# A window-attention and stream-mixing kernel: mixing coefficients moved to rows by 32x128 row tiles in four PSUM banks

### What is the reference?

```python
def _L0_ffn_ref(x, W_res, W_pre, W_post, H_res_base, H_pre_base, H_post_base, gate, W_branch):
    # n = 4 streams of C = 128; x here is the layer-normalised input
    x_norm = x * jax.lax.rsqrt(jnp.mean(x * x, axis=-1, keepdims=True) + RMS_EPS)
    H_res_logits = (x_norm @ W_res.T).reshape(B, T, n, n) + H_res_base
    ...
    H_res = sinkhorn_log(H_res_logits)         # 50 iterations, tau = 0.1
    H_pre = jax.nn.softmax(H_pre_logits, axis=-1)
    H_post = jax.nn.softmax(H_post_logits, axis=-1)
    g = jax.nn.sigmoid(gate)[0]
    H_res = (1.0 - g) * I + g * H_res
    x_streams = x.reshape(B, T, n, C)
    x_pre = jnp.einsum('btnc,btn->btc', x_streams, H_pre)
    y = x_pre @ W_branch
    x_mixed = jnp.einsum('btij,btjc->btic', H_res, x_streams)
    y_distributed = jnp.einsum('btc,btn->btnc', y, H_post)
    return (x_mixed + y_distributed).reshape(B, T, nC)
x = x + jnp.tanh(g_ffn[0]) * _L0_ffn_ref(_layernorm(x, axis=-1), ...)
```

### What was edited?

The deviations no longer go into `h_tok` on VectorE. GpSimd writes them, with zeros beside the diagonal, into a part of `logit` that is free by then, and TensorE accumulates them with the coefficients in PSUM. The move to rows takes only the 32 tokens of a row tile as contraction, so weights are 32x128 in place of 128x128, and the four row tiles write four PSUM banks instead of quarters of one. The banks are those of the Sinkhorn sums and reciprocals, so TensorE waits for the last multiplies. The copy to `h_row` is split in two: the first two pairs, then the rest. The last iteration stands behind the loop (8 iterations a turn, 6 turns, in place of 7 and 7), and its last half has no sums.

```diff
-UNROLL = 7
-assert (ITERS - 1) % UNROLL == 0
+UNROLL = 8
+assert (ITERS - 2) % UNROLL == 0
...
-        o_ps = pb("o_ps", [P, 2, 512])
-        a_ps = pb("a_ps", [P, 512])
-        b_ps = pb("b_ps", [P, 512])
+        banks = pb("banks", [P, 4, 512])
+        o_ps, a_ps, b_ps = banks[:, 0:2], banks[:, 2], banks[:, 3]
+        h_ps = banks[:, :, 0:PAIRS * NS].rearrange("p t (a k) -> p t a k", k=NS)
+        diag_tok = logit[:, :, 0:NS * NS].rearrange("p a (j k) -> p a j k", j=NS)
...
+                def rows_of_tokens(src, first):
+
+                    for j in range(NS):
+                        for t in range(QT):
+                            r, c0 = slice(t * TR, (t + 1) * TR), t * P + NS - 1 - j
+                            mm = pe.matmul(h_ps[:, t], pick_sb[r, c0:c0 + P], src[r, :, j, :],
+                                           start=first and j == 0, stop=not first and j == NS - 1, skip_group_check=True)
+                    return mm
...
+                pe.wait_ge(diag_rdy, 1)
+                pe.wait_ge(u_ev, PAIRS)
+                for k in range(STREAMS):
+                    pe.wait_ge(red[k], HALVES)
+                    pe.wait_ge(mul[k], HALVES)
+                rows_of_tokens(diag_tok, True)
                 pe.wait_ge(vec_b, VB["h"])
-                to_rows(h_tok, NS, b_ps, h_mv)
+                rows_of_tokens(h_tok, False).then_inc(h_mv, 1)
                 run_mix(pe, rows_mixed, 4)
...
-                with v.Fori(0, (ITERS - 1) // UNROLL) as i:
-                    for it in range(UNROLL):
-
-                        for half, over, sum_other in ((0, over_j, sum_cols), (1, over_i, sum_rows)):
-                            n = i * (2 * UNROLL) + (it * 2 + half)
-                            scale(0, n, over)
-                            scale(1, n, over)
+                def halves_of(it, last):
+
+                    for half, over, sum_other in ((0, over_j, sum_cols), (1, over_i, sum_rows)):
+                        n = it * 2 + half
+                        more = not (last and half == 1)
+                        scale(0, n, over)
+                        scale(1, n, over)
+                        if more:
                             v.wait_ge(mul[0], n + 1)
                             sum_other(0)
                             v.wait_ge(mul[1], n + 1)
                             sum_other(1)
-                            scale(2, n, over)
+                        scale(2, n, over)
+                        if more:
                             v.wait_ge(mul[2], n + 1)
                             sum_other(2)
 
+                with v.Fori(0, (ITERS - 2) // UNROLL) as i:
+                    for it in range(UNROLL):
+                        halves_of(i * UNROLL + it, False)
+                halves_of(ITERS - 2, True)
...
-                dg = h_tok[:].rearrange("p a j k -> p a (j k)")[:, :, 0:NS * NS:NS + 1]
-                last(v.tensor_tensor(dg, dg, diag.unsqueeze(2).broadcast_to([P, PAIRS, NS]), ALU.add))
...
                         if s.at(-4).exists():
                             v.wait_ge(hx_mm, s.p - 3)
+                        if s.fixed and s.p == 2:
+                            v.wait_ge(h_row_rdy, 2)
                         v.tensor_tensor(h_bd[s.c % 4][:], tok_mask, own_token(h_row, s), ALU.mult).then_inc(h_rdy[0], 1)
...
                 a.wait_ge(h_mv, 1)
-                a.copy(flat(h_row), b_ps[:, 0:QT * PAIRS * NS]).then_inc(h_row_rdy, 1)
+                a.copy(h_row[:, :, 0:2], h_ps[:, :, 0:2]).then_inc(h_row_rdy, 1)
+                a.copy(h_row[:, :, 2:PAIRS], h_ps[:, :, 2:PAIRS]).then_inc(h_row_rdy, 1)
...
+                pool.wait_ge(vec_b, VB["g"])
+                pool.memset(diag_tok, 0.0).then_inc(diag_0, 1)
+                pool.wait_ge(diag_0, 1)
+                dg = logit[:, :, 0:NS * NS:NS + 1]
+                pool.tensor_copy(dg, tok[:, 6, :].unsqueeze(2).broadcast_to([P, PAIRS, NS])).then_inc(diag_rdy, 1)
                 pool.wait_ge(g_row_rdy, 1)
...
+                        if s.fixed and s.p == 3:
+                            pool.wait_ge(h_row_rdy, 2)
```

More of the change, by code:

```diff
@@ L206, in build @@
         s_ps = [pb(f"s_ps{k}", [P, BANKS * GT * V, KW]) for k in range(NG)]
-        o_ps = pb("o_ps", [P, 2, 512])
-        a_ps = pb("a_ps", [P, 512])
-        b_ps = pb("b_ps", [P, 512])
+        banks = pb("banks", [P, 4, 512])
+        o_ps, a_ps, b_ps = banks[:, 0:2], banks[:, 2], banks[:, 3]
+        h_ps = banks[:, :, 0:PAIRS * NS].rearrange("p t (a k) -> p t a k", k=NS)
+        diag_tok = logit[:, :, 0:NS * NS].rearrange("p a (j k) -> p a j k", j=NS)
         l_ps = a_ps[:, 0:NLOG]
         sums_k, lns_k, recs = ([t[:, c * 64:c * 64 + PAIRS * NS].rearrange("p (a n) -> p a n", n=NS)
-                                for t in (o_ps[:, 0], o_ps[:, 1], b_ps[:])] for c in range(3))
+                                for t in (o_ps[:, 0], o_ps[:, 1], b_ps)] for c in range(3))
         m_ps = [s_ps[k // BANKS][:, (k % BANKS) * GT * V:(k % BANKS + 1) * GT * V].rearrange("p a k -> p (a k)")
@@ L239, in build @@
         u_mm, u_ev = sem("u_mm"), sem("u_ev")
+        diag_0, diag_rdy = sem("diag_0"), sem("diag_rdy")
         g_rdy, gz_mm, gz_ev, y_rdy = sem("g_rdy"), sem("gz_mm"), sem("gz_ev"), sem("y_rdy")
@@ L525, in pair @@
                         pe.wait_ge(v_ev, s1.p + 1)
-                        pe.matmul(b_ps[:], w5_sb[:, 1, :], ctx_in[s1.b][:], start=True, stop=True).then_inc(k_mm, 1)
+                        pe.matmul(b_ps, w5_sb[:, 1, :], ctx_in[s1.b][:], start=True, stop=True).then_inc(k_mm, 1)
                     if second.at(-1).exists():
@@ L689, in pair @@
                         settle(v)
-                        v.scalar_tensor_tensor(x2[m2.b][:], b_ps[:], gains[:, 0:1], x_res[m2.b][:],
+                        v.scalar_tensor_tensor(x2[m2.b][:], b_ps, gains[:, 0:1], x_res[m2.b][:],
                                                ALU.mult, ALU.add).then_inc(x2_rdy, 1)
@@ L926, in pair @@
                         settle(a)
-                        a.activation(v_sb[s1.b][:, PAD:PAD + T], b_ps[:], ACT.Identity,
+                        a.activation(v_sb[s1.b][:, PAD:PAD + T], b_ps, ACT.Identity,
                                      bias=small_sb[:, C_BV:C_BV + 1]).then_inc(v_ev, 1)
@@ L939, in pair @@
                         settle(a)
-                        a.copy(q_sb[s1.b], a_ps[:]).then_inc(q_ev, 1)
+                        a.copy(q_sb[s1.b], a_ps).then_inc(q_ev, 1)
                     if s1.exists():
@@ L947, in pair @@
                         for h in range(V):
-                            ins = a.activation(k_bd[s1.b][:, h, PAD:PAD + T], b_ps[:], ACT.Identity,
+                            ins = a.activation(k_bd[s1.b][:, h, PAD:PAD + T], b_ps, ACT.Identity,
                                                scale=head_mask[:, h:h + 1], bias=bk_head[:, h:h + 1])
@@ L963, in pair @@
                         settle(a)
-                        a.copy(xr_t[m2.b][:], a_ps[:]).then_inc(xt_ev, 1)
+                        a.copy(xr_t[m2.b][:], a_ps).then_inc(xt_ev, 1)
                     if s.fixed and s.p == PAIRS + 1:
@@ L1033, in copy_mixed @@
                         a.wait_ge(gz_mm, n - 3)
-                    a.copy(mix_t[n % 4][:], a_ps[:]).then_inc(u_ev, 1)
+                    a.copy(mix_t[n % 4][:], a_ps).then_inc(u_ev, 1)
                 def copy_branch(n):
@@ L1140, in _ @@
                 run_mix(pool, row_coefficients, 4)
-VB = {"w": 10, "z_sub": 18, "gates_sub": 20, "row_sum": 21, "col_sub": 24, "col_sum": 27, "col_ln": 30, "g": 32, "h": 34}
+VB = {"w": 10, "z_sub": 18, "gates_sub": 20, "row_sum": 21, "col_sub": 24, "col_sum": 27, "col_ln": 30, "g": 32, "h": 33}
 def kernel(**inputs):
```

### What does the profiler show before the change?

How to read it: one execution, slowest core, us unless ns; L and a number is a source line. 1 busy time by engine, 2 the same in 40 slices (tenths; PEclk the granted TensorE clock), 3 DMA queues, 4 the chain that set the end, 5 groups by cost and what they waited for, 6 DMA issues and landing times.

```text
span 403.8 us, 14568 instructions
## 1 busy us (share of the span) xinstructions
PE 261.2 (65%) x5216; PEld 189.4 (47%) x5216; DVE 326.8 (81%) x897; ACT 219.9 (54%) x921; POOL 196.8 (49%) x324
## 2 busy tenths in 40 slices
PE   1276878888888888888887662605455554401794
PEld 0043545556465555556455442605455554301794
DVE  4547988888898988889788526997888888999595
ACT  3325466555755566555653312676777777777200
POOL 4435776678666786678745420004344444100162
PEclk9999999999999999999999855555878887555999
DMA  6033445534553354444333005900000000000058
GB/s 216 22 116 69 130 125 150 141 88 125 151 147 100 107 154 145 142 107 119 113 101 98 28 27 175 268 2 0 0 1 0 2 0 0 1 0 2 0 156 261
DMA packets 27866, 36.20 MB, mean 90 GB/s; under 512 B 4768, under 2 KB 13216, under 8 KB 27808
## 3 DMA queue, kind: packets, MB, share of 16 engines
q1 hardware_dynamic: 27808, 35.39, 31.0%
HBM read 17.65 MB, written 8.39 MB: 64 GB/s over the span
## 4 chain that ended last, share of the span: by engine, by line
DVE 37%; issue 19%; POOL 17%; ACT 14%; PE 9%; POOLq 1%; DVEq 1%; DMA 1%; ACTq 0%; SPq 0%
DVE m L823 9%; POOL q_bd L1093 7%; DVE negmax L655 6%; DVE o_ps L817 5%; PE s_ps L595 4%; DVE b_ps L817 3%; DVE stats L699 2%; DVE prob L660 2%; POOL z_all L1064 2%; POOL x_res L1104 2%; ACT v_sb L927 2%; ACT prob L893 2%; PE b_ps L541 2%; DVE x L690 2%; DVE o_ps L814 2%
## 5 line engine op out<-in xcount | busy, mean ns | idle before, releaser
L577 PE MATMUL a_ps<-gbd,xr_all 128*128 128x128 f32 x128 | 26.3, 371 | 47.3 <-ACT xn L1034 17.7
L677 DVE STREAM_TRANSPOSE prob_t<-prob 128x1024 f32<-128x1024 f32 x32 | 39.9, 1246 | 17.8 <-ACT prob L893 17.8
L1093 POOL TENSOR_SCALAR q_bd<-z_all,small_sb,consts_sb 128x512 f32<-128x512 f32 x64 | 48.4, 771 | 8.1 <-ACT z_all L940 8.1
L893 ACT ACTIVATE prob<-prob 128x1024 f32<-128x1024 f32 x32 | 33.9, 1059 | 33.6 <-DVE prob L660 33.6
L1064 POOL TENSOR_TENSOR z_all<-o_all,rden 128x512 f32<-128x512 f32 x32 | 34.0, 1061 | 25.7 <-ACT rden L906 25.7
L577 PEld LDWEIGHTS a_ps<-gbd,xr_all 128*128 128x128 f32 x128 | 22.8, 268 | 50.4 <-POOL gbd L1112 45.0
L660 DVE TENSOR_TENSOR prob<-s_ps,negmax 128x1024 f32<-128x1024 f32 x32 | 39.2, 1225 | 5.8 <-DVE negmax L655 5.5
L823 DVE TENSOR_TENSOR m<-m,o_ps 128x80 f32<-128x80 f32 x196 | 37.1, 231 | 8.1 <-ACT o_ps L1017 7.4
L655 DVE TENSOR_REDUCE negmax<-s_ps 128x32 f32<-128x1024 f32 x32 | 38.4, 1199 | 6.4 <-PE s_ps L456 6.4
L474 PE MATMUL o_ps<-v_bd,prob_t 128*32 128x68 f32 x2048 | 37.7, 224 | 4.4 <-issue 2.4
L456 PEld LDWEIGHTS s_ps<-k_bd,q_bd 64*64 64x64 f32 x2048 | 33.5, 137 | 14.0 <-issue 14.0
(11 more groups left out here) (136 smaller groups left out, 679.6 us busy)
## 6 DMA issues: line engine op xcount, KB each, us to landing
v_bd<-v_t SPq DMA_DIRECT2D x64, 72.2 KB, 2.2
x_in<-x SPq DMA_DIRECT2D x16, 256.0 KB, 3.4
ctx_in<-ctx SPq DMA_DIRECT2D x16, 256.0 KB, 3.0
x_res<-x SPq DMA_DIRECT2D x16, 256.0 KB, 3.8
xn_scratch<-xn SPq DMA_DIRECT2D x16, 256.0 KB, 2.6
out<-z_all SPq DMA_DIRECT2D x16, 256.0 KB, 2.7
v_bd<-v_t SPq DMA_DIRECT2D x64, 36.1 KB, 2.2
v_bd<-v_t SPq DMA_DIRECT2D x64, 34.0 KB, 2.2
```

The lines of the kernel that those rows point to most:

```text
L577: mm = pe.matmul(a_ps[:, c], row(xr_all, s)[:, c], gbd[s.b][:, t].rearrange("p a i -> p (a i)"), start=True, stop=True)
L677: v.transpose(prob_t[n.b][:].rearrange("p j e h u t -> p (j e h u t)"), prob[n.b][:].rearrange("p a k -> p (a k)")).then_inc(tr, 1)
L893: a.activation(prob[n.b][:], prob[n.b][:], ACT.Exp, scale=SCALE).then_inc(ex, 1)
L1093: ins = pool.tensor_scalar(q_bd[s1.b][:, :, k, :], q_sb[s1.b].rearrange("p (a t) -> p a t", t=TB), small_sb[:, C_BQ:C_BQ + 1], side_mask[: ...
```

### What were the times without the change?

| what | value |
|---|---|
| time, median of 3 runs | 406.25 us (405.34 to 406.26) |
| the profiled execution's own time | 405.59 us |
| its span in the profile | 403.8 us |
| busy: TensorE matmul / VectorE / ScalarE / GpSimd | 261.2 / 326.8 / 219.9 / 196.8 us |
| Sinkhorn's last multiply ends (from the span's start) | 377.14 us |
| move to rows, first matmul to last | 378.18 to 381.97 us |

### Faster or slower?

The kernel now needs 0.84% less time.

The changed kernel took 402.78 us (median of 7 runs, 401.64 to 403.58) beside 405.99 us before (median of 7, 404.87 to 407.88); the ratio is 0.9916, 95% interval 0.9900 to 0.9932. The profiled execution took 401.64 us, the shortest of the seven, with a span of 399.9 us against 403.8.

The account below looks back on a forecast made before the run. One chain, from VectorE's last multiply through the move, copy and spreading to the mixing, sets the time. Spreading 2.5 us earlier plus 0.1 to 0.2 us from the loop: 403.6 us, 402.3 to 405.2 eight times in ten.

Parts of the forecast that it names:

- The sum: Whole forecast gain: the spreading starts 2.5 us earlier, plus 0.1 to 0.2 us for one loop turn fewer.
- a pass: TensorE's move to rows: 32 records of 32x128 tiles at an estimated 37 ns, 1.2 us; before, 3.79 us.
- way to the other side: In the move, row tiles' weight loads follow one another at 118 ns: 64 records 7.6 us, about 409 us; slower 0.06.
- The last sums: End of Sinkhorn: dropping the third sum starts h_tok near 377.18, not 377.37, 0.2 us; dropping the first two frees nothing.
- the addition of the deviations: After h_tok is made: adding the diagonal leaves VectorE, saving 0.3 us.
- the copy: ScalarE's copy after the move: the short first copy takes perhaps half of the whole one's 0.37 us.
- when the branch products leave TensorE: Before the move: they leave at 377.26, so only some 0.4 us of the deviations' pass hides behind h_tok.
- the mixing's clock should stand: After the move: TensorE rests as long as before, the mixing keeps its 0.98 clock and only shifts.
- The loop: Sinkhorn iterations: one loop turn fewer, counted at 0.1 to 0.2 us.

### Why was the prediction right, and which steps missed?

The forecast was 403.6 us, 402.3 to 405.2; the time was 402.78 us. The sum was 2.6 us, the median moved by 3.2 us. The changed kernel was traced twice. The stretch below is the time from the end of Sinkhorn's last multiply to the start of VectorE's first spreading; a pass is one trip of the move's 16 matmuls, 32 records in the trace, through TensorE.

**The main cause of the gain is that the move to rows now runs on four row tiles at once.** A pass takes 1.12 us in place of 3.79. Exchanging the two loops, so that one row tile's four matmuls follow one another, made the same two passes 4.55 us long in place of 1.99, put the stretch at 5.22 us, and the kernel took 407.2 us beside 407.0 before: no gain was left. That run exchanged neighbours' rows and neighbours' banks together, so which of the two lets them overlap is not separated. Putting the old move back and keeping the rest gave a stretch of 5.12 us, against 5.32 before, and 406.3 us beside 407.0, within the uncertainty of no change. The prediction priced a pass at 1.2 us, 37 ns a record, from the score matmuls, which keep four 64x64 tiles busy at 18.6 ns a record, doubled for twice the weight columns. That held: 31 ns. Its way to the other side, a tile's loads in succession at 118 ns each, was too dear: made to follow one another they took 71 ns. The Trainium skill, "TensorE: Matmul & The Clock Gate", Part 3, says that matmuls on distinct groups of 32 rows run concurrently and gives 3.07 times for four row tiles with 512 moving columns. This case agrees on the overlap: with 64 moving columns the same matmuls took 1.99 us in turn and 4.55 us in succession, 2.3 times. "TensorEngine Tiling (Array Packing)" in the Trainium skill, Gotcha 1, wants different row tiles in different PSUM banks; the four banks of this move are in line with that, and no run here had this move's row tiles in one bank.

The old move also issued its matmuls in the exchanged order, each four adding into one region of a bank. That a new order alone, with 128x128 weights, brings the gain was not run. The mixing speaks against it: its 128x128 matmuls write four different regions of a bank in turn and took 114 ns a record at full clock (14.57 us for 128), though with 128 moving columns in place of 64.

**The last sums, the addition of the deviations and the copy.** Priced at 0.2 us, 0.3 us and half of 0.37. The first is exact: h_tok starts 0.03 us after the last multiply instead of 0.23. The first copy took 0.19 us, as priced. The deviations' 0.3 us are true for VectorE but are not a gain of their own: with the deviations put back on VectorE and one pass in place of two, the stretch was 2.40 us, against 2.50 in the changed kernel's second trace, where TensorE came free about as early, and 3.48 in its first. Accumulating them on TensorE gains nothing there. Where TensorE comes free late it costs a pass, 0.94 us by the first trace, in which h_tok was ready 0.64 us before the move began; that case was not run without the pass.

**The step that missed: when the branch products leave TensorE.** Branch products are the matmuls that TensorE does while Sinkhorn runs; those of the last four pairs stand just ahead of the move in its queue. The prediction took their end from one trace, 0.12 us after the last multiply, and let the pass for the deviations begin there. They are released by a count of multiplies, but last as long as the clock makes them: in the first trace of the changed kernel the clock rose later (0.50 from 375 to 376 us, 0.76 in the trace before), their second half took 3.11 us in place of 2.10, and they ended 1.19 us after the last multiply; in the second trace they ended 0.04 us before it. So the stretch, 5.32 us before, was 3.48 us in one and 2.50 us in the other, where the prediction had 2.8. With the products released 1.2 us earlier the first pass began 0.15 us after the last multiply and the stretch was 2.50 us.

**The step that missed: the mixing's clock should stand.** The prediction let the mixing only shift, at its clock of before. TensorE did rest about as long as before, 2.0 us against 2.1, and in the first trace the mixing ran at 1.00 and took 14.57 us. In the second it fell to 0.50, the lower of its two levels (1.2 GHz of 2.4), soon after the mixing began, and the mixing took 16.20 us. The kernel with the old move showed the same 16.20 us after the same rest (2.13 us, against 2.14 in the trace before, where it ran at full clock), so the new move is not needed for it; it falls on some executions. Whether the kernel before has it in some of its own is not shown, as only one was traced. Five added matmuls in the rest, whose results nobody reads, brought 14.57 us again in one trace and 401.65 us (401.53 to 402.12), against 402.98 us (401.74 to 403.53) for the changed kernel beside it.

**The loop.** One turn fewer was counted at 0.1 to 0.2 us; first multiply to last shrank by 0.24 and 0.29 us, and by 0.17 with the old move put back. Dropping the first two of the last sums, counted at nothing, is some 0.04 us of this: the last multiply starts 0.54 us after the one ahead of it, in place of 0.58.

**Where the 3.2 us come from.** The two traces give 1.84 and 2.82 us in the stretch and about 0.25 us in the loop, 2.1 to 3.1 us together. The rest lies in parts that differ among the traces: the start of the iterations (255.2 to 256.6 us), the mixing (14.57 or 16.20 us in the changed kernel) and the last stores (4.42 us in the trace before, 4.18 with the old move put back, 3.91 and 3.76 in the changed kernel). Of the other executions before only a mean clock over the whole span is known, so that remainder stays open. That the forecast came within 0.8 us of the median is therefore in part luck: its 2.8 us of stretch lay between the two measured ones, and it counted neither the 1.63 us that a falling clock costs the mixing nor the 0.7 to 1.3 us by which the iterations began earlier in both traces.

### What carries over to other kernels?

When a matmul has wide weights, few moving columns and needs only some rows of its contraction, consider splitting it into row tiles and issuing these in turn, each to its own bank, as here: in this kernel the order in the queue decided whether they overlapped. When the work before a critical matmul is released by a counter but runs on TensorE at a clock that may be at either level, allow for its duration at the lower one. A shortened chain is best judged by its own stretch in several traces, since a clock that falls later can hide a microsecond of it: here 14.57 us of mixing became 16.20.

### What did the runs show of the hardware?

- 32x128 weights with 64 moving columns in f32 took 31 ns a record with the four row tiles in turn, each in its own bank, and 71 ns with each tile's records in succession, both at clock 1.00; 128x128 weights with the same columns, in succession, took 118 ns.
- A rest of TensorE of about 2 us was followed by the full clock in the traces of the kernel before and the first of the changed one, and by a fall to 0.50 in five others (the old move, the exchanged loops, the deviations on VectorE, the earlier products, the changed kernel again); the mixing then took 16.20 or 17.22 us in place of 14.57. With 1.38 of these 2.0 us filled by matmuls whose results nobody reads it took 14.57 us, in one trace.
